# Three PSUM copies moved from ScalarE to VectorE, and a shorter same-engine wait distance, in an attention and FFN layer

**Profile.** One profiled execution on the slowest core, in us unless ns is written; L12 is line 12 of the kernel. 1 busy time (PEld: TensorE's weight loads), 2 busy tenths in 40 slices (PEclk: granted clock), 3 DMA queues, 4 the chain that ended last, 5 costly groups with the idle time before them and its releaser, 6 DMA issues.

```text
span 6297.3 us, 54728 instructions; the slowest of 8 cores (6256.6 to 6297.3 us)
## 1 busy us (share of the span) xinstructions
PE 3208.0 (51%) x17839; PEld 1768.8 (28%) x17994; DVE 1802.7 (29%) x3739; ACT 1312.3 (21%) x2586; POOL 154.6 (2%) x278
## 2 busy tenths in 40 slices
PE   0355555545455545555445435555555555555555
PEld 0233333333333333333233222222222222222222
DVE  1232333343433323233333312222222222222222
ACT  0121112111112111111111112222222222222222
POOL 0000000000000000000000000000000000000000
PEclk9855656555655555555565558888888888888888
DMA  3110101010111010010110131000000000000000
GB/s 102 53 44 25 44 25 46 30 57 32 56 33 46 27 39 29 31 37 30 49 40 30 47 124 29 24 24 24 24 24 24 24 24 24 24 25 25 24 25 24
DMA packets 109196, 230.68 MB, mean 37 GB/s; under 512 B 53845, under 2 KB 54630, under 8 KB 103798
## 3 DMA queue, kind: packets, MB, share of 16 engines
q1 hardware_dynamic: 91702, 180.74, 9.3%
q0 software_dynamic: 17216, 46.45, 2.1%
HBM read 155.54 MB, written 58.72 MB: 34 GB/s over the span
## 4 chain that ended last, share of the span: by engine, by line
PE 37%; DVE 22%; issue 13%; ACT 10%; DMA 9%; SPq 6%; DVEq 1%; ACTq 0%; another core or an unknown queue 0%; POOL 0%; POOLq 0%
PE PY L1012 7%; PE PSM L700 6%; SPq L878 4%; PE PVG L545 3%; PE PK L504 3%; DVE BPART L913 3%; ACT HG L908 3%; PE PYW L948 3%; PE PSM L704 2%; PE PH L897 2%; DMA scr_w2q<-WQP 2%; SPq L146 2%; DVE PBF L719 2%; PE PK L743 2%; PE PVG L728 1%
## 5 line engine op out<-in xcount | busy, mean ns | idle before, releaser
L897 PE MATMUL PH<-W1Q,XQF 128*128 128x512 bf16 x2004 | 537.0, 413 | 652.9 <-DMA XQF<-scr_xq 521.4
L1012 PE MATMUL PY<-W2Q,HQF 128*128 128x512 bf16 x1984 | 479.9, 381 | 146.5 <-DVE HQF L1004 115.9
L897 PEld LDWEIGHTS PH<-W1Q,XQF 128*128 128x128 bf16 x2048 | 192.7, 103 | 944.2 <-issue 788.5
L913 DVE TENSOR_REDUCE BPART<-HG 128x1 f32<-128x512 f32 x256 | 175.6, 686 | 917.5 <-ACT HG L908 917.5
L700 PE MATMUL PSM<-UFLAT,ONE 1*128 1x128 f32 x1024 | 405.6, 497 | 0.0
L719 DVE TENSOR_TENSOR PBF<-PQS,EBF 128x128 bf16<-128x128 f32 x512 | 136.2, 291 | 870.4 <-ACT EBF L711 868.2
L481 PE MATMUL PSM<-WAB,XNF 128*128 128x16 bf16 x256 | 11.6, 174 | 690.8 <-ACT XNF L478 690.8
L545 PE MATMUL PVG<-WG,XNF 128*128 128x512 bf16 x512 | 190.2, 553 | 329.6 <-DVE VB L540 329.6
L711 ACT ACTIVATE EBF<-PSM,WNT 128x128 bf16<-128x128 f32 x512 | 146.4, 367 | 949.5 <-PE PSM L704 949.3
L1012 PEld LDWEIGHTS PY<-W2Q,HQF 128*128 128x128 bf16 x2048 | 182.7, 97 | 405.0 <-issue 224.7
L988 ACT ACTIVATE HQI<-HG,c_qs 128x512 int8<-128x512 f32 x256 | 184.7, 722 | 479.5 <-DVE HQS L994 448.9
(11 more groups left out here) (206 smaller groups left out, 4696.4 us busy)
## 6 DMA issues: line engine op xcount, KB each, us to landing
WST<-w1t SPq DMA_DIRECT2D x32, 1024.0 KB, 5.9
WST<-w2t SPq DMA_DIRECT2D x64, 512.0 KB, 3.9
XCH<-x SPq DMA_DIRECT2D x32, 512.0 KB, 6.2
XRES<-x SPq DMA_DIRECT2D x32, 512.0 KB, 6.1
y<-GT SPq DMA_DIRECT2D x32, 512.0 KB, 3.0
scr_xq<-XQB POOLq DMA_DIRECT2D x32, 256.0 KB, 2.3
scr_g<-GB POOLq DMA_DIRECT2D x32, 256.0 KB, 2.3
scr_att<-ATB POOLq DMA_DIRECT2D x32, 256.0 KB, 3.3
```

What stands on the lines that cost most here:

```text
L897: fns = [(lambda os=os, kt=kt, pp=pp: lambda e: e.matmul((PH1 if pp == 0 else PH2)[:, 0:512], XQF[:, kt * 128:(kt + 1) * 128], W1Q[:, kt * ...
L913: one("v", (lambda os=os: lambda e: e.reduce_max(out=BPART[:, os:os + 1], in_=HG[:, os * 512:(os + 1) * 512], axis=AX, apply_absolute_valu ...
L1012: lambda e: e.matmul(PY[:, ns * 512:(ns + 1) * 512], HQF[pp][:, i * 128:(i + 1) * 128], W2Q[:, kt * E + ns * 512: kt * E + (ns + 1) * 512] ...
```

**Old kernel.**

| | us |
|---|---|
| median of 2 runs | 6290.11 |
| lowest and highest | 6287.95, 6292.28 |
| the profiled execution, its own time | 6298.83 |
| span of its slowest core (core 0) | 6297.3 |
| spans of its eight cores | 6256.6 to 6297.3 |

**Task.**

```python
xn = layernorm(x)
# attention: 16 heads of 64
q = l2norm(xn @ Wq); k = l2norm(xn @ Wk); v = xn @ Wv
dt = softplus(xn @ Wa + dt_bias)
alpha = exp(-exp(A_log) * dt)
cum_log = cumsum(log(alpha + 1e-8), axis=1)
l_mat = where(causal, exp(cum_log_i - cum_log_j), 0)
out = (q @ k.T * l_mat) @ v
out = out * rsqrt(mean(out*out) + 1e-6) * rms_w
att = out * silu(xn @ Wg) @ Wo
# FFN, activations rounded to 8 bits and weights to -1, 0, 1
h = gelu(bitlinear(xn, w1, b1))
y = x + att + bitlinear(h, w2, b2)
```

**Modification.** The copy of PQS to XNF and both copies of PVG to EUW are recorded for VectorE in place of ScalarE, at the same places in the list. `HAZ` goes from 16 to 10.

```diff
-    HAZ = 16
+    HAZ = 10
...
-        one("s", lambda e: e.copy(out=XNF[:], in_=PQS[:]),
+        one("v", lambda e: e.tensor_copy(out=XNF[:], in_=PQS[:]),
             reads=[rPQS], writes=[rb["XNF"]])
...
-        one("s", lambda e: e.copy(out=EUW[:], in_=PVG[:]),
+        one("v", lambda e: e.tensor_copy(out=EUW[:], in_=PVG[:]),
             reads=[rPVG], writes=[rb["EUW"]])
         one("v", lambda e: e.tensor_mul(QTF[:], PQS[:], EUW[:]),
             reads=[rPQS, rb["EUW"]], writes=[rb["QTF"]])
...
-        one("s", lambda e: e.copy(out=EUW[:], in_=PVG[:]),
+        one("v", lambda e: e.tensor_copy(out=EUW[:], in_=PVG[:]),
             reads=[rPVG, rb["EUW"]], writes=[rb["EUW"]])
         one("v", lambda e: e.tensor_mul(KHF[:], PK[:], EUW[:]),
             reads=[rPK, rb["EUW"]], writes=[rb["KHF"]])
```

**Predicted.** No engine bounds it; queued weight work delays XNF and the path to KB and G. Terms -114.5 + 38.4 + 12.8 + 0.2 = -63.1 us from 6298.83 give 6235.7, or 6227 scaled to the median; range 6207 to 6250.

**After the run.** The kernel now needs 1.2% less time.

| | before | changed kernel |
|---|---|---|
| median of the runs, us | 6293.14 (6 runs) | 6214.23 (7 runs) |
| lowest and highest | 6287.95, 6295.42 | 6210.58, 6220.06 |
| slowest core in the profile | 6297.3 | 6213.5 |
| mean span of the eight cores | 6282.3 | 6201.7 |

The ratio is 0.9876, with a 95% interval of 0.9864 to 0.9888: the kernel became 1.24% faster. The forecast was 6227 us, 1.0% faster. In some executions, whatever the kernel, the cores of one die have a lower granted clock in the records and run longer, by up to 1% (6364 us in one execution of the kernel before, where the median of its set was 6298).

What follows compares the result with a forecast made beforehand.

Steps and rivals of the forecast that it cites:

- Part 1: XNF on VectorE in 16 chunks behind absolute sums: KB then waits for L494 instead of PK; 114.5 us gained.
- X: Moment when XNF starts on ScalarE in the old kernel, behind the weight work; 547.92 in the chunk shown.
- Part 2: XNF on VectorE in 15 chunks behind quantization: it waits for VectorE's last two weight instructions; 38.4 us lost.
- Part 3: Two EUW copies per chunk on VectorE, 0.20 us dearer each, hops between operations kept; 12.8 us lost.
- Part 4: HAZ from 16 to 10: dropped waits are covered by others, so zero; at most 8 us less.
- Rival C: TensorE idles longer before G, so all of G runs at the lower clock: 20 us more, 6247 us; 10%.
- Rival A: All of TensorE's wait for XNF goes and KB follows PK directly: 187 us gained, 6155 us; 3%.
- rival B: The load of XCH bounds VectorE's front of the next chunk, making the kernel slower, up to 6341 us; 3%.
- Rival D: HAZ gives 8 us or the EUW copies' hops vanish, giving 6 us: 6213 us; 6%.

Runs made afterwards that it cites:

- EUW run: Only the two EUW copies moved to VectorE, against the kernel before; ratio 1.0038 (1.0008 to 1.0069).
- XNF alone: Only the XNF copy moved to VectorE, HAZ still 16, against the kernel before; 6198.17 us, ratio 0.9864.
- three delays: Against the run with weight work inside the chunk: one or two scratch copies ahead of XNF, or XNF on VectorE; ratios 0.9178, 0.9252, 0.9202.

**Why the prediction was right, and where it was off.**

The forecast was -63 us by its sum, and the mean of the cores moved by -80.5. Step by step:

- **Part 1** forecast -114.5 and measured -121.2 us. The mechanism is as put: the wait for N16 takes the place of the wait for XNF, and the run with N16 recorded later shows that it is this wait. The size was off by 0.4 us a chunk: L488 starts at X, where the last activation of the weight pass ends, and not at X + 0.1 (536.84, while the read of the accumulator lasts to 536.92), KB follows L494 in 0.10 us and not in 0.17, and the weight passes end 0.2 us sooner behind the start of ATB (9.93 to 9.76 and 15.99 to 15.78 us, means of the cores). That is 5.8 of the 6.7 us. One of the signs named was wrong: VectorE's wait for N16 did not stay as large or grow, but fell from 92.8 to 67.5 us over eight chunks. The prediction's own sum has it so, as L494 comes 2.03 us sooner and XNF's copy of 1.2 us now lies in what was idle time.
- **Part 2** forecast +38.4 and measured +38.7 us (23.8 for w1 against 24.5, 14.9 for w2 against 13.9; that the total fits so closely is partly luck, since the two errors cancel). The run with XNF on VectorE behind absolute sums alone takes it away.
- **Part 3** forecast +12.8 us with hops kept, measured +13.3. In the EUW run 3.2 us came back at L728, whose wait for ScalarE fell away. The prediction did not look for waits that a move makes needless further down.
- **Part 4** forecast zero and measured none in phase A. The reason given, that every dropped wait was covered by another, holds: the number of wait instructions is the same on every engine.
- **Rival C**, the colder clock, went the other way. TensorE rests longer ahead of G in the chunks behind absolute sums, 11.6 and 17.4 us in the mean where it was 10.5 and 10.6, and G got shorter, 6.11 to 5.81 and 6.10 to 5.70 us. Behind quantization, where the rest is as long as before, G to GB did not shrink (+0.8 us, against -5.6 behind absolute sums). With what follows G this is -5.7 us in the changed kernel and -9.3 with XNF alone. The step that failed is the bound of +20 us on one side only: the rows showed G between the two levels, so it could move both ways. The rule of the Trainium skill that was weighed there ("TensorE: Matmul & The Clock Gate", Part 1: an idle array falls to the half rate, and a longer pause does it no further harm) has no loss in it, and the trace shows none; it has no gain in it either, and the trace shows a small one.
- **Rival A** is refuted by the 9.25 us of wait at L494, **rival B** by L383, which has no wait in the rows above, and by KB to VB, which moved by -1.1 us in 31 chunks. The load of XCH does bind, but only once N16 no longer does.
- **Rival D** names the time that was measured, 6213 us, but both of its reasons failed: HAZ gave nothing, and the hops of EUW stayed. That the result lies inside the stated range, 13 us below the forecast, is owed to a lower bound that was drawn for these reasons. (With 5 us on either side, C and D give 6208 to 6252; the prediction wrote 6207 to 6250.)
- Phase B (-2.1 us) and the time up to the first ATB (+2.4) cancel. Phase B moved by -2.3 to +4.6 us in the runs that don't touch it.

So the terms that were named came out within 7 us each, and about 10 of the missing 17 us were small terms that were not in the sum at all, both in the direction of faster: 5.7 in G and what follows it, and 4.8 in KHT to MSB, of which L728 explains 3.5. The page "VectorE: DVE Perf Modes" of the Trainium skill (Specifications; The TRN2 errata), by which all three copies are at the wrong engine, is right on the price of a copy: the estimate from its figures is 1.19 us on VectorE and 1.00 us on ScalarE, and XNF's copy measured 1.22 and 0.99. Where nothing stands ahead of XNF, in the run with the weight work inside the chunk, ScalarE is the better place too. Where weight work stands ahead, the place in the queue is worth 7.6 us a chunk and the copy's price 0.2.

**What to carry to other kernels.**

A long wait for a cheap instruction is a question of what stands ahead of it in its queue. Moving it to another engine gains only up to the next instruction on the path that needs the blocked engine (here 7.6 of 16 to 22 us), and it loses wherever the new queue is the fuller one; work that waits for DMAs is better recorded in pieces where its engines idle anyway, which gave 525 us here against 80. Price each context of a moved instruction by itself: one edit was worth -7.6, -7.6, +3.0 and +2.1 us a chunk in the four kinds of chunk.

**What the runs showed of the hardware that was not expected.**

- Each wait on the list of a matmul cost TensorE 0.10 to 0.11 us, even where its semaphore had long been reached: from the last product to L728 it was 0.15 us with one wait, 0.25 to 0.27 with two and 0.36 with three. ScalarE's copy, the third, had ended 10 us earlier (595.92, L728 at 605.92).
- A burst of TensorE that starts 0.9 to 2.0 us later, behind a longer pause, ran 15 to 30 us faster over 31 chunks, by more time at the higher clock (PK's matmuls 281 ns in the mean without a delay, 268 ns with XNF on VectorE; granted clock from XNF's end to KB 0.61 and 0.66). Of the three delays 17 to 62% did not reach the end (10.4 of 27.4, 16.4 of 40.8 and 51.0 of 61.5 us did), so an experiment that adds a small delay can show less than its price.
